# Second attention of a four-block transformer: stacked projections, scores made twice, norm inside the phase

## The edit

The norm phase ahead is dropped and its work is done inside the attention phase, one sequence after the other (`MhaNorm`). Queries and keys of eight heads are projected densely into 128 rows, and six DMAs for each unit copy 16-row pieces into stacks of 48 rows (queries: high, low, high; keys: high, high, low), so that one product makes the scores. These scores only give VectorE the row maxima. The maxima are split in two parts on GpSimd, turned by TensorE, copied by ScalarE, and put by two DMAs into rows 48 and 49 of the query stack, against rows of ones in the key stack. A second product with the keys on the output partitions gives the shifted scores, ScalarE takes the exponential, and its FP32 result is the stationary operand of the product with the values (16 columns and one of ones, which gives the row sum). VectorE divides once for each four heads. The scores run three units ahead; the projections of the second sequence are put between units. The loop over the sequences is unrolled.

```diff
-        norm_phase(c, "bn", c.x, False)
         mha_phase(c, "b")
...
+        def stack(sp, u):
+            b, h, base, pair = unit(u)
...
+            for dst, n, blocks in ((qs, q, (d_hi, d_lo, d_hi)), (ks, q + 1, (d_hi, d_hi, d_lo))):
+                for i, src in enumerate(blocks):
+                    sp.dma_start(dst[base + i * MHA_D:base + (i + 1) * MHA_D, pair, toks].bitcast(F32),
+                                 src[rows_of, n, toks].bitcast(F32)).then_inc(stack_in[u % 8].sem, 16)
+
+        def scores(pe, u, i):
+            b, h, base, pair = unit(u)
+            t, e = QT - 1 - i, QT * u + i
+            if i == 0:
+                pe.wait_ge(stack_in[u % 8].sem, stack_in[u % 8].at(96 * (u // 8 + 1)))
+            pe.wait_ge(maxed.sem, maxed.at(e - 1))
+            w = max(256, P * (t + 1))
+            pe.matmul(S[e % 2][:, 0:w], qs[base:base + MHA_ROWS, pair, b * SEQ + t * P:b * SEQ + (t + 1) * P],
+                      ks[base:base + MHA_ROWS, pair, b * SEQ:b * SEQ + w], start=True, stop=False, skip_group_check=True)
+            pe.matmul(S[e % 2][:, t * P:(t + 1) * P], eye16[:, :], mask16[:, :], start=False, stop=True,
+                      skip_group_check=True).then_inc(scored.sem, 1)
+
+        def turn_shift(pe, u):
+            pe.wait_ge(shift_lo.sem, shift_lo.at(u + 1))
+            pe.wait_ge(rows_done.sem, rows_done.at(u))
+            pe.transpose(turned_rows, shift[:, u, :].bitcast(F32), c.ident[:, :]).then_inc(shift_turned.sem, 1)
+
+        def place_rows(sp, u):
+            b, h, base, pair = unit(u)
+            sp.wait_ge(rows_done.sem, rows_done.at(u + 1))
+            for n in range(2):
+                row = qs[base + MHA_ROWS + n:base + MHA_ROWS + n + 1, pair, b * SEQ:(b + 1) * SEQ].bitcast(F32)
+                sp.dma_start(bass.AP(tensor=row.tensor, offset=row.offset, ap=[list(row.ap[0]), [P, QT], [1, P]]),
+                             rows[n * QT:(n + 1) * QT, u % 4, :]).then_inc(rows_in[u % 4].sem, 16)
+
+        def rescore(pe, u, kt):
+            b, h, base, pair = unit(u)
+            if kt == 0:
+                pe.wait_ge(rows_in[u % 4].sem, rows_in[u % 4].at(32 * (u // 4 + 1)))
+            pe.wait_ge(exped.sem, exped.at(QT * u + kt - 1))
+            q0 = min(kt * P, SEQ - 256)
+            pe.matmul(T[kt % 2][:, 0:SEQ - q0], ks[base:base + MHA_SHIFTED, pair, b * SEQ + kt * P:b * SEQ + (kt + 1) * P],
+                      qs[base:base + MHA_SHIFTED, pair, b * SEQ + q0:(b + 1) * SEQ], start=True, stop=False,
+                      skip_group_check=True)
+            pe.matmul(T[kt % 2][:, kt * P - q0:(kt + 1) * P - q0], mask16[:, :], eye16[:, :], start=False, stop=True,
+                      skip_group_check=True).then_inc(rescored.sem, 1)
+
+        def exp(act, u, kt):
+            act.wait_ge(rescored.sem, rescored.at(QT * u + kt + 1))
+            act.wait_ge(pv_done.sem, pv_done.at(u - 1))
+            q0 = min(kt * P, SEQ - 256)
+            act.activation(prob_part(u, kt, kt, QT), T[kt % 2][:, kt * P - q0:SEQ - q0], ACT.Exp
+                           ).then_inc(exped.sem, 1)
+
+        def values(pe, u, t):
...
+            for kt in range(t + 1):
+                ins = pe.matmul(outputs(g)[:, t, j, :], prob_part(u, kt, t, t + 1), v[:, QT * b + kt, h, :],
+                                start=kt == 0, stop=kt == t, skip_group_check=True)
...
             def _(sp):
...
+                for u in range(MHA_HALF):
+                    stack(sp, u)
+                for u in range(MHA_UNITS):
+                    place_rows(sp, u)
+                    if u >= 2 and u + 6 < MHA_UNITS:
+                        stack(sp, u + 6)
...
             def _(pe):
...
+                for u in range(MHA_UNITS):
                     for t in range(QT):
+                        if u + MHA_LEAD < MHA_UNITS:
+                            scores(pe, u + MHA_LEAD, t)
+                        rescore(pe, u, t)
+                        if u >= 1:
+                            values(pe, u - 1, t)
+                        if t == 1 and u in MHA_X_AT:
+                            job_pe(pe, MHA_X_AT[u])
+                        if t == 2 and u + MHA_LEAD - 1 < MHA_UNITS:
+                            turn_shift(pe, u + MHA_LEAD - 1)
```

More of the change, by code:

```diff
@@ L1867 @@
 MHA_HEADS, MHA_D = 16, 16
-GROUP = 4
-GROUPS = MHA_HEADS // GROUP
 MHA_HALF = MHA_HEADS // 2
-DIAG = P + MHA_D
-HALF_COLS = MHA_HALF * DIAG
+MHA_GROUP = 4
+MHA_GROUPS = MHA_HEADS // MHA_GROUP
+MHA_UNITS = BATCH * MHA_HEADS
+MHA_ROWS, MHA_SHIFTED = 3 * MHA_D, 3 * MHA_D + 2
+MHA_LEAD = 3
+V_COLS = MHA_D + 1
+MHA_X = [("qk", 0, 0), ("v", 0, 0), ("qk", 1, 0), ("qk", 1, 1), ("qk", 1, 2), ("qk", 1, 3), ("v", 1, 0), ("v", 1, 1),
+         ("z", 0, 0), ("z", 0, 1), ("o", 0, 0), ("o", 0, 1), ("z", 1, 0), ("z", 1, 1), ("o", 1, 0)]
@@ new lines, with __init__, part, moments @@
+MHA_X_AT = dict(zip((1, 3, 5, 7, 9, 11, 12, 18, 20, 22, 27), MHA_X[2:13]))
+class MhaNorm:
+    def __init__(self, c, ctx, name, banks, xn):
+        sb = lambda n, s: c.sb(ctx, f"{name}_{n}", s)
+        sem = lambda n: c.sem(ctx, f"{name}_{n}")
+        self.c, self.banks, self.xn = c, banks, xn
+        self.stats, self.mv = sb("stats", [P, TILES, 6]), sb("mv", [P, TILES, 2])
+        self.sd, self.rstd = sb("sd", [P, TILES]), sb("rstd", [P, TILES])
+        self.stat, self.aggr, self.shifted, self.rooted, self.inverted = [sem(n) for n in (
+            "stat", "aggr", "shifted", "rooted", "inverted")]
+        self.normed, self.turned, self.hi_done, self.lo_done = [sem(n) for n in (
+            "normed", "turned", "hi_done", "lo_done")]
+    def part(self, x, b, kt):
+        return x[:, kt, b * SEQ:(b + 1) * SEQ]
+    def moments(self, dve, b):
+        tiles = range(QT * b, QT * b + QT)
+        for t in tiles:
+            dve.bn_stats(self.stats[:, t, :], self.c.x[:, t, :]).then_inc(self.stat.sem, 1)
+        for t in tiles:
+            dve.wait_ge(self.stat.sem, self.stat.at(t + 1))
+            dve.bn_aggr(self.mv[:, t, :], self.stats[:, t, :]).then_inc(self.aggr.sem, 1)
+        dve.wait_ge(self.aggr.sem, self.aggr.at(QT * b + QT))
+        some = slice(QT * b, QT * b + QT)
+        dve.tensor_scalar(self.sd[:, some], self.mv[:, some, 1], LN_EPS, None, ALU.add).then_inc(self.shifted.sem, 1)
+    def root(self, act, b):
+        some = slice(QT * b, QT * b + QT)
+        act.wait_ge(self.shifted.sem, self.shifted.at(b + 1))
+        act.activation(self.sd[:, some], self.sd[:, some], ACT.Sqrt).then_inc(self.rooted.sem, 1)
+    def apply(self, dve, b):
+        some = slice(QT * b, QT * b + QT)
+        dve.wait_ge(self.rooted.sem, self.rooted.at(b + 1))
+        dve.reciprocal(self.rstd[:, some], self.sd[:, some]).then_inc(self.inverted.sem, 1)
+        dve.wait_ge(self.inverted.sem, self.inverted.at(b + 1))
+        for t in range(QT * b, QT * b + QT):
+            dve.tensor_scalar(self.xn[:, t, :], self.c.x[:, t, :], self.mv[:, t, 0:1], self.rstd[:, t:t + 1],
+                              ALU.subtract, ALU.mult).then_inc(self.normed.sem, 1)
+    def turn(self, pe, b):
+        for t in range(QT):
+            pe.wait_ge(self.normed.sem, self.normed.at(QT * b + t + 1))
+            for kt in range(KT):
+                ins = pe.transpose(self.banks[b][kt][:, t * P:(t + 1) * P],
+                                   self.xn[:, QT * b + t, kt * P:(kt + 1) * P], self.c.ident[:, :])
+        ins.then_inc(self.turned.sem, 1)
+    def hi(self, act, b):
+        act.wait_ge(self.turned.sem, self.turned.at(b + 1))
+        for kt in range(KT):
+            act.copy(self.part(self.c.hT_hi, b, kt), self.banks[b][kt][:, :]).then_inc(self.hi_done.sem, 1)
+    def lo(self, dve, b):
+        for kt in range(KT):
+            dve.wait_ge(self.hi_done.sem, self.hi_done.at(KT * b + kt + 1))
+            dve.tensor_tensor(self.part(self.c.hT_lo, b, kt), self.banks[b][kt][:, :],
+                              self.part(self.c.hT_hi, b, kt).bitcast(F32), ALU.subtract).then_inc(self.lo_done.sem, 1)
@@ L1882, in mha_phase @@
         sb = lambda n, s, dt=F32: c.sb(ctx, f"{name}_{n}", s, dt)
[L1883 to L1886, removed]
+        sem = lambda n: c.sem(ctx, f"{name}_{n}")
+        S, T = [c.ps(ctx, f"{name}_S{n}") for n in range(2)], [c.ps(ctx, f"{name}_T{n}") for n in range(2)]
+        O, X, R = [c.ps(ctx, f"{name}_O{n}") for n in range(2)], c.ps(ctx, f"{name}_X"), c.ps(ctx, f"{name}_R")
@@ L1887, in mha_phase @@
+        norm = MhaNorm(c, ctx, f"{name}n", (S, T), c.hT[:, :, :].rearrange("p k t -> p (k t)").rearrange(
+            "p (t h) -> p t h", h=HID))
         eye16, mask16 = sb("eye16", [P, P], BF16), sb("mask16", [P, P], BF16)
-        w_raw = a.prob[0][:, :].rearrange("p (k m) -> p k m", k=KT)
-        wv = a.prob[1][:, 0:SEQ].rearrange("p (k m) -> p k m", k=KT)
-        w_hi, w_lo = sb("w_hi", [P, KT, 2 * GROUPS * P], F32R), sb("w_lo", [P, KT, 2 * GROUPS * P], F32R)
+        w_raw = [sb(f"w_raw{n}", [P, KT, HID]) for n in range(3)]
@@ L1892, in mha_phase @@
```

(266 more changed lines are left out.)

89 lines of the change are left out of this document (38 added, 51 removed).

## The program it belongs to

```python
x = x + mla(layernorm(x))
x = x + ffn(layernorm(x))
x = x + attn_b(layernorm(x))     # <- the change acts here
x = x + ffn(layernorm(x))

def attn_b(x, Wq, Wk, Wv, Wo):   # x: 2 x 512 x 256, 16 heads of 16
    q, k, v = [(x @ W.T).reshape(B, T, 16, 16).transpose(0, 2, 1, 3) for W in (Wq, Wk, Wv)]
    att = einsum('bhtd,bhsd->bhts', q, k) / sqrt(16) + causal_mask
    z = einsum('bhts,bhsd->bhtd', softmax(att), v)
    return z.transpose(0, 2, 1, 3).reshape(B, T, D) @ Wo.T
```

## Where the time went without the edit

| what | value |
|---|---|
| median of 3 runs | 2635.46 us |
| the profiled execution's own time | 2636.34 us |
| span of its trace | 2634.6 us |
| TensorE matmul busy in the span | 2442.0 us (93%) |
| TensorE weight load busy | 2055.1 us (78%) |
| VectorE / ScalarE / GpSimd busy | 1856.9 / 1529.2 / 1345.9 us |
| norm of the second attention, first statistics | 1417.6 us |
| second attention, last add to the residual starts | 1728.5 us |

### Profiler output for the unedited kernel

The page is one execution under the profiler, slowest core; times in us unless marked ns, Lnnn a source line. Parts: engine busy times, 40 slices in busy tenths (PEclk is TensorE's granted clock), DMA queues, the critical chain, the costliest instruction groups (busy, mean ns, idle before and its releaser), DMA issues. The chain is left out here.

```text
span 2634.6 us, 48739 instructions
## 1 busy us (share of the span) xinstructions
PE 2442.0 (93%) x14504; PEld 2055.1 (78%) x14504; DVE 1856.9 (70%) x3953; ACT 1529.2 (58%) x3729; POOL 1345.9 (51%) x1362
## 2 busy tenths in 40 slices
PE   5899999779999999789996999978999999969998
PEld 2788888668888888678885676757888888858887
DVE  5788888778888888645555465677888888755555
ACT  2566666467877787433332454557878777623333
POOL 1566666367767676223333333448767676413232
PEclk8899999889999999889998798989999999979999
DMA  1000000100101000033331000010000000023332
GB/s 35 12 11 10 13 9 10 40 13 21 33 1 33 1 24 1 14 102 104 111 107 51 1 1 1 0 42 19 25 17 19 16 21 3 1 67 110 109 108 86
DMA packets 100587, 92.46 MB, mean 35 GB/s; under 512 B 12050, under 2 KB 90178, under 8 KB 100420
## 3 DMA queue, kind: packets, MB, share of 16 engines
q1 hardware_dynamic: 100420, 90.45, 11.1%
HBM read 89.09 MB, written 1.32 MB: 34 GB/s over the span
## 5 line engine op out<-in xcount | busy, mean ns | idle before, releaser
L286 POOL TENSOR_TENSOR f0g_prob<-f0g_prob,f0g_rinv 128x128 f32<-128x128 f32 (+3 forms) x256 | 230.5, 901 | 134.6 <-DVE f0g_rinv L279 128.8
L286 POOL TENSOR_TENSOR f1g_prob<-f1g_prob,f1g_rinv 128x128 f32<-128x128 f32 (+3 forms) x256 | 230.7, 901 | 134.2 <-DVE f1g_rinv L279 128.6
L1737 POOL TENSOR_TENSOR f1e_scaled<-f1e_gate,f1e_weight 128x512 f32<-128x512 f32 x66 | 85.4, 1294 | 239.8 <-ACT f1e_gate L1724 236.8
L1737 POOL TENSOR_TENSOR f0e_scaled<-f0e_gate,f0e_weight 128x512 f32<-128x512 f32 x66 | 85.4, 1294 | 239.7 <-ACT f0e_gate L1724 236.7
L286 POOL TENSOR_TENSOR a_prob<-a_prob,a_rinv 128x512 f32<-128x512 f32 x128 | 133.3, 1041 | 132.8 <-DVE a_rinv L279 129.9
L307 ACT CAST f0g_pt_hi<-f0g_T 128x128 fp32r<-128x128 f32 (+3 forms) x256 | 109.4, 428 | 90.1 <-PE f0g_T L293 89.8
L286 POOL TENSOR_TENSOR b_prob<-b_prob,b_rinv 128x128 f32<-128x128 f32 (+3 forms) x128 | 91.9, 721 | 135.9 <-DVE b_rinv L279 135.8
L307 ACT CAST f1g_pt_hi<-f1g_T 128x128 fp32r<-128x128 f32 (+3 forms) x256 | 109.4, 428 | 89.3 <-PE f1g_T L293 88.9
L263 DVE TENSOR_REDUCE f0g_negmax<-f0g_S 128x1 f32<-128x128 f32 (+3 forms) x256 | 124.0, 484 | 44.9 <-PE f0g_S L258 44.7
L263 DVE TENSOR_REDUCE f1g_negmax<-f1g_S 128x1 f32<-128x128 f32 (+3 forms) x256 | 124.0, 484 | 44.7 <-PE f1g_S L258 44.6
L273 ACT ACTIVATE f1g_prob<-f1g_S,f1g_negmax 128x128 f32<-128x128 f32 (+3 forms) x256 | 136.1, 532 | 25.6 <-DVE f1g_negmax L263 22.4
(11 more groups left out here) (522 smaller groups left out, 9709.4 us busy)
## 6 DMA issues: line engine op xcount, KB each, us to landing
f0e_weight<-w_table SPq DMA_DIRECT2D x33, 512.0 KB, 3.7
f1e_weight<-w_table SPq DMA_DIRECT2D x33, 512.0 KB, 3.6
hT<-in_L_ffn_Wo SPq DMA_DIRECT2D x64, 128.0 KB, 2.1
f0g_wq_raw<-in_L_ffn_Wq SPq DMA_DIRECT2D x32, 128.0 KB, 2.3
f0m_raw<-in_L_ffn_Wg SPq DMA_DIRECT2D x32, 128.0 KB, 2.1
f0m_raw<-in_L_ffn_Wu SPq DMA_DIRECT2D x32, 128.0 KB, 2.3
f0m_raw<-in_L_ffn_Wd SPq DMA_DIRECT2D x32, 128.0 KB, 2.2
f1g_wq_raw<-in_L_ffn_Wq SPq DMA_DIRECT2D x32, 128.0 KB, 2.3
```

What stands on the lines that cost most here:

```text
L286: pool.tensor_tensor(part, part, self.rinv[:, n].broadcast_to([P, w]), ALU.mult).then_inc(self.normed.sem, 1)
L1737: pool.tensor_tensor(scaled[half][:, :], gate[half][:, :], weight[slot][:, half * 512:half * 512 + 512], ALU.mult).then_inc(weighed.sem, 1)
```

## A guess before measuring

TensorE was taken to set the pace: 32 units 182 us, projections, transposes and output about 14, tail 6, start 43, together 245 against 311.5 us. That is 66 us less: 2570 us, range 2525 to 2627.

## Measured

Slower: a run takes 3.8% more time than it did.

The kernel after takes 2733.06 us (median of 4 runs, 2731.97 to 2736.0) against 2635.64 us before (now the median of 4 runs): a ratio of 1.0376, 95% interval 1.0357 to 1.0395. The profiled execution has a span of 2733.8 us.

The account below looks back on a forecast made before the run.

Parts of the forecast that it names:

- the price of a unit: Second attention, one head of one sequence on TensorE: 5.1 us at full clock, about 5.7 at the clock of before; 32 units 182 us.
- scoring four tiles twice: Score products with masks in each unit: an estimated 1.4 us for four tiles, 2.8 us for both scorings.
- thin value products and waits on DMA'd rows: Counter-case in the second attention: TensorE idle, clock at half, units 10.2 us, kernel about 2714 us; slower had chance 0.13.
- The start: From the norm to the first scores: 45 us before, kept at 43 because 48 stacking DMAs precede the first shift rows.
- VectorE, ScalarE and the queue: In the units of the second attention: these were to stay under the unit's time, TensorE setting the pace.

## Review

### Why the prediction was wrong: the clock halved, and changing row heights costs time

The forecast was 66 us less, 2570 us; the kernel became 97 us slower, 2733.06 against 2635.64 us. The main cause is TensorE's clock. In the 32 units of the second attention (one head of one sequence each) the granted clock is 0.50, 1.2 of 2.4 GHz, where it was 0.84 to 0.89 on average before, while TensorE's records leave no gap in 352 us.

The step that failed is the price of a unit: the forecast put it at 5.1 us at full clock and, with the clock taken to stay as it was before, at 5.7. A unit measures 10.64 us; 4.9 us over the forecast, 32 times, is 158 us, and 2570 and 158 make 2728. Two errors stand in it, about 4.0 us for the clock and 1.5 us for the size of the work, less the 0.6 us that the forecast allowed for the clock:

- The clock. At the full level the changed unit takes about 6.6 us, an estimate: with value products widened to 128 columns it measured 6.68 there, and widening costs 0.09 where both widths were seen at full clock, with the scores on 128 rows (4.65 against 4.56 us). So the lower level costs about 4.0 us a unit, 129 us in 32, more than the whole loss. Without that loss the kernel would, by this estimate, have come to about 2604 us, faster than before.
- The size of the score products. Of the 5.1 us, 2.8 were for scoring four tiles twice, worked out from tiles of three products on 32 rows with one mask. With widened values at full clock the eight products with their masks took 3.8 us in a unit. A product on 48 rows, set between masks on 128 rows, costs 0.24 to 0.27 us more for 256 keys than one on 128 rows, at either clock; for 512 keys, with its mask, it takes 0.59 us instead of 0.36 at full clock. With scores on 128 rows a unit takes 4.56 us at full clock, not 6.6: some 2.0 us a unit, 65 us in all, which would have been lost at full clock too. The Trainium skill ("TensorEngine Tiling (Array Packing)", Key Properties) says that changing the tiling mode drains TensorE. The traces show the loss of 0.24 to 0.27 us a pair where 48 and 128 rows alternate; whether that is such a change of mode, no row here shows.

What holds the clock down was told apart by changing rows and columns of the products in place:

| scores on | values 17 columns wide | values 128 columns wide |
|---|---|---|
| 48 and 50 rows | 2733.06 us, clock 0.50 | 2621.97 us, 0.50 and 1.00 by stretches |
| 128 rows | 2584.85 us, 0.50 and 1.00 by stretches | 2537.64 us, clock 1.00 |

Either change alone brings the full level for part of the units, both together for all. Part of the gain by 128 rows is the row height's own 65 us; the granted clock shows the rest. Leaving out nine of ten value products did not raise the clock (0.52, 2633.85 us), and neither did eight more products of 128 rows and 512 columns a unit (0.53, 2845.51 us). So the short-row scores and the thin values hold it down together. Two things stay open. Going to 128 rows took away the short rows and, with them, the time lost at each change of height, and it changed the operands' numbers; which of these counts for the clock was not separated. And where in the mix the level turns cannot be read from these runs: the kernel before, too, had stretches at either level (0.53 from 1466 to 1498 us, 1.00 from 1500 to 1538 us).

The Trainium skill ("TensorE: Matmul & The Clock Gate", What's actually happening) says that the throttled state is the default and activity releases it. This trace shows that records without a gap are not enough for that: 352 us of them at 0.50.

The prediction had named this outcome: thin value products and waits on DMA'd rows leave TensorE so idle that the clock sits at half, units take 10.2 us and the kernel 2714 us. The number is nearly what came. The forecast gave slower a chance of 0.13, and the reason was half right: thin products, but not idle time. Waits on the DMA'd rows come to one of 14.7 us at the start; with the rows sent earlier that wait vanished, one of 6.0 us for a stack was left, and the kernel took 2729.4 us, no difference beyond the intervals of the ratios. With scores on 128 rows and wide values the clock held 1.00 behind a wait of 15.3 us. The start, put at 43 us, took 51.5 (first statistics at 1414.1, first shifted score at 1465.6 us). That VectorE, ScalarE and the queue would stay under the unit's time held.

### What to carry to other kernels

Count a TensorE change not only in instructions and columns: ask how many rows and columns of the array the new mix fills, and price it at both levels of the clock. Here 10.64 us against about 6.6 for the same unit decided the outcome, and records without a gap hid it. Products on 48 or 50 rows, set next to products on 128, cost time at each change of height here; cutting three products on 32 rows to one on 48 saves less than the product count says.

### What the runs showed that was not expected

- More work was faster: value products seven and a half times as wide took 111 us off the kernel (2733.06 to 2621.97 us).
- With values 128 columns wide and scores on 48 rows the same loop ran for 80 us at 0.50 and then for 80 us at 1.00, with no gap in between. The rise came behind the output projection, eight records on 128 rows and 256 columns, and the level held. In the kernel after, with values 17 columns wide, the same projection raised the clock too, but the level was lost again within 3.6 us.
- Eight more products on 128 rows and 512 columns in each unit left the clock at 0.53.
- The weight load of a mask on 128 rows started 0.30 us late behind products on 48 or 50 rows (37.3 us over 122); with scores on 128 rows and wide values such waits came to 6.3 us over 37, at full clock.
